# Slice weights with logits two tiles ahead, and dense tiles' levels by exclusive or and minimum

### What is the reference?

```python
# L0 attention: B=4, N=2048, H=8 heads, G=64 slices
sw = jax.nn.softmax((xm @ W_slice.T + b_slice) / temp, axis=-1)
snorm = sw.sum(2)
st = jnp.einsum('bhnc,bhng->bhgc', fx, sw) / (snorm + 1e-05)[..., None]
...
# L3 ffn: 8 heads, 64 keys on each of two sides, top 16 of the pair sums
scores, idx = jax.lax.top_k(sim, PK_TOPK)
index = (idx0[..., :, None] + idx1[..., None, :]).reshape(b, n, HEADS, PK_TOPK * PK_TOPK)
score = (scores[0][..., :, None] + scores[1][..., None, :]).reshape(b, n, HEADS, PK_TOPK * PK_TOPK)
final_scores, pk_idx = jax.lax.top_k(score, FINAL_TOPK)
...
k = jnp.einsum('bnhk,bnhkd->bnhd', kv_scores, keys_table[ind])
v = jnp.einsum('bnhk,bnhkd->bnhd', kv_scores, values_table[ind])
# then causal attention of q on k, v, and Wo
```

### What does the change do?

In the slice weights the logits get three buffers in place of two, and the weights, maxima and sums four; TensorE makes the logits of tile t+2 ahead of the wait for tile t, and ScalarE copies out the transposes of tile t-2 where it copied those of t-1. The transposes' buffers stay two.

In the dense tiles the 128 x 2048 comparison of key numbers with the chosen numbers, the 128 x 2048 multiplication by the counts, and the sums over 16 places become: packed whole numbers (32 times the key number, plus 31, less the count), one 128 x 2048 exclusive or with 32 times each key's number, and minima over the 16 places, the last of them with 31. The grid is read as int16 where it was bfloat16. `least` and the sign of `lift` follow the new code; `fold_keys` makes its constants once.

```diff
         read_back(nc, A, h, swT, ow)
 
 
+SRING, LRING = 4, 3
+
+
 def slice_weights(nc, A, h, ident, ones, swT, raw):
     with Scope(nc, "pw") as s0:
         hn = s0.sb("hn", [P, NT, D])
...
             with Scope(nc, "pb") as u:
                 haug = u.sb("haug", [P, TPB, D + 1])
                 hTt = u.sb("hTt", [D + 1, 2, CH])
-                top, tot = u.sb("top", [P, 2, HD]), u.sb("tot", [P, 2, HD])
-                sw = u.sb("sw", [P, 2, HD, GS])
+                top, tot = u.sb("top", [P, SRING, HD]), u.sb("tot", [P, SRING, HD])
+                sw = u.sb("sw", [P, SRING, HD, GS])
                 T = u.ps("T", [D, CH])
-                L2 = [u.ps(f"L{i}", [P, HD, GS]) for i in range(2)]
+                L3 = [u.ps(f"L{i}", [P, HD, GS]) for i in range(LRING)]
                 X2 = [u.ps(f"X{i}", [P, CJ, P]) for i in range(2)]
                 M = u.ps("M", [P, CJ, D + 1])
                 copied, turned, fetched = u.sem("copied"), u.sem("turned"), u.sem("fetched")
...
 
                     def logits(t):
                         pe.wait_ge(fetched, t // 4 + 1)
-                        if t >= 2:
-                            pe.wait_ge(lowered, t - 1)
-                        pe.matmul(L2[t % 2][:].rearrange("p h g -> p (h g)"), hTt[:, t // 4 % 2, t % 4 * P:(t % 4 + 1) * P],
+                        if t >= LRING:
+                            pe.wait_ge(lowered, t - LRING + 1)
+                        pe.matmul(L3[t % LRING][:].rearrange("p h g -> p (h g)"), hTt[:, t // 4 % 2, t % 4 * P:(t % 4 + 1) * P],
                                   wf[:], start=True, stop=True).then_inc(made, 1)
 
                     turn(0)
                     logits(0)
+                    logits(1)
                     for t in range(TPB):
                         if t % 4 == 0 and t + 4 < TPB:
                             turn(t // 4 + 1)
-                        if t + 1 < TPB:
-                            logits(t + 1)
+                        if t + 2 < TPB:
+                            logits(t + 2)
                         pe.wait_ge(ready, t + 1)
                         if t >= 2:
                             pe.wait_ge(kept, t - 1)
-                        flat = sw[:, t % 2].rearrange("p h g -> p (h g)")
+                        flat = sw[:, t % SRING].rearrange("p h g -> p (h g)")
                         for c in range(CJ):
                             pe.matmul(M[:, c, :], flat[:, c * P:(c + 1) * P], haug[:, t, :], start=(t == 0 and c == 0),
                                       stop=(t == TPB - 1), skip_group_check=True)
...
                         if t % 4 == 0 and t + 4 < TPB:
                             fetch(t // 4 + 1)
                         act.wait_ge(lowered, t + 1)
-                        act.activation(sw[:, t % 2], sw[:, t % 2], ACT.Exp).then_inc(expd, 1)
-                        if t >= 1:
-                            keep(t - 1)
+                        act.activation(sw[:, t % SRING], sw[:, t % SRING], ACT.Exp).then_inc(expd, 1)
+                        if t >= 2:
+                            keep(t - 2)
+                    keep(TPB - 2)
                     keep(TPB - 1)
 
                 @block.vector
                 def _(dve):
                     def lower(t):
                         dve.wait_ge(made, t + 1)
-                        dve.tensor_reduce(top[:, t % 2], L2[t % 2][:], AX, ALU.max)
+                        dve.tensor_reduce(top[:, t % SRING], L3[t % LRING][:], AX, ALU.max)
                         dve.drain()
-                        if t >= 2:
-                            dve.wait_ge(flipped, t - 1)
-                        dve.tensor_tensor(sw[:, t % 2], L2[t % 2][:], bc(top[:, t % 2], GS), ALU.subtract).then_inc(lowered, 1)
+                        if t >= SRING:
+                            dve.wait_ge(flipped, t - SRING + 1)
+                        dve.tensor_tensor(sw[:, t % SRING], L3[t % LRING][:], bc(top[:, t % SRING], GS), ALU.subtract).then_inc(lowered, 1)
 
                     lower(0)
                     for t in range(TPB):
                         if t + 1 < TPB:
                             lower(t + 1)
                         dve.wait_ge(expd, t + 1)
-                        dve.tensor_reduce(tot[:, t % 2], sw[:, t % 2], AX, ALU.add)
+                        dve.tensor_reduce(tot[:, t % SRING], sw[:, t % SRING], AX, ALU.add)
                         dve.drain()
-                        dve.reciprocal(tot[:, t % 2], tot[:, t % 2])
+                        dve.reciprocal(tot[:, t % SRING], tot[:, t % SRING])
                         dve.drain()
-                        dve.tensor_tensor(sw[:, t % 2], sw[:, t % 2], bc(tot[:, t % 2], GS), ALU.mult).then_inc(ready, 1)
+                        dve.tensor_tensor(sw[:, t % SRING], sw[:, t % SRING], bc(tot[:, t % SRING], GS), ALU.mult).then_inc(ready, 1)
                     dve.wait_ge(flipped, TPB)
                     dve.tensor_copy(raw[:, b], M[:])
 
...
 TILES = KEYS * KEYS // P
 COPIES = TOPK * GQ // QUADS
 GOT, RING = 4, 5
-ABSENT = 99.0
+ABSENT = float(TOPK)
 HIGH, NARROW = 4, 4
 WIDE_CELLS = HIGH * TOPK
 CELLS = WIDE_CELLS + (TOPK - HIGH) * NARROW
...
         with Scope(nc, "l3k") as s:
             wsim, iota = s.sb("wsim", [P, G2 * KEYS]), s.sb("iota", [P, TOPK, TOPK], BF16)
             wq, wo = s.sb("wq", [P, HEADS, 2 * D]), s.sb("wo", [P, HEADS, D])
-            mask, lanes = s.sb("mask", [P, P]), s.sb("lanes", [P, KEYS, TOPK], BF16)
+            mask, lanes = s.sb("mask", [P, P]), s.sb("lanes", [P, KEYS, TOPK], I16)
             sel, counts = s.sb("sel", [P, TILES, P], BF16), s.sb("counts", [P, 2, TOPK], BF16)
             push, least = s.sb("push", [P, P], BF16), s.sb("least", [P, 1])
             fold_keys(nc, A, ident, wsim, iota, wq, wo, mask, lanes, sel, counts, push, least)
             mix_heads(nc, A["l3_table"], h, hT, ident, ones, wsim, iota, wq, wo, mask, lanes, sel, counts, push,
                       least)
+
+
+I16, CODES = mybir.dt.int16, 2 * TOPK
 
 
 def fold_keys(nc, A, ident, wsim, iota, wq_all, wo_all, mask, lanes, sel, counts, push, least):
...
         def _(pool):
             pool.iota(iota_i[:], [[0, TOPK], [1, TOPK]], base=0, channel_multiplier=0)
             pool.drain()
-            pool.iota(lanes_i[:], [[1, KEYS], [0, TOPK]], base=0, channel_multiplier=0)
+            pool.iota(lanes_i[:], [[CODES, KEYS], [0, TOPK]], base=0, channel_multiplier=0)
             pool.drain()
             pool.iota(down_i[:], [[-1, TOPK]], base=int(ABSENT), channel_multiplier=0).then_inc(counted, 1)
             pool.drain()
...
         def _(dve):
             dve.tensor_copy(sel[0:D].rearrange("p t (j k) -> p (t j) k", j=2), bm(ident[0:D, 0:D], 2 * TILES))
             dve.tensor_scalar(push[:], ident[:], -APART, None, ALU.mult)
-            dve.memset(least[:], ABSENT + 1.0)
+            dve.memset(least[:], ABSENT + 1.0 - 2 * (CODES - 1))
             dve.tensor_copy(sel[D:P].rearrange("p t (j k) -> p (t j) k", j=2), bc(ident[D:P, D:P], KEYS))
             dve.wait_ge(counted, 1)
             dve.tensor_copy(iota[:].rearrange("p a b -> p (a b)"), iota_i[:])
...
         best, where = u.sb("best", [P, QUAD, 2, TOPK]), u.sb("where", [P, QUAD, 2, TOPK], U32)
         whereb, partb = u.sb("whereb", [P, 2, QUAD, TOPK], BF16), u.sb("partb", [P, 2, QUAD, TOPK], BF16)
         pair, pair2 = u.sb("pair", [P, CELLS]), u.sb("pair2", [P, CELLS])
-        hot = u.sb("hot", [P, 2 * KEYS * TOPK], BF16)
+        hot, code = u.sb("hot", [P, 2 * KEYS * TOPK], BF16), u.sb("code", [P, 2, TOPK], I16)
         final, pos = u.sb("final", [P, 2, QUAD, TOPK]), u.sb("pos", [P, QUAD, TOPK], U32)
         part, side = u.sb("part", [P, 2, QUAD, TOPK], U32), u.sb("side", [P, 2, QUAD, TOPK])
         rowf, row = u.sb("rowf", [P, QUAD, TOPK]), u.sb("row", [P, RING, QUAD, TOPK], U32)
...
 
             def lift(k):
                 act.wait_ge(levelled, k + 1)
-                act.activation(V[:], S[:, 3 * CH:] if k in second else DX[:], ACT.Relu, bias=least[:], scale=-1.0).then_inc(lifted, 1)
+                act.activation(V[:], S[:, 3 * CH:] if k in second else DX[:], ACT.Relu, bias=least[:], scale=1.0).then_inc(lifted, 1)
 
             def grow(k):
                 act.wait_ge(crossed, k + 1)
...
                     dve.drain()
 
             def rank(t, half):
-                grid = hot[:].rearrange("p (s k a) -> p s k a", s=2, k=KEYS)
+                grid = hot[:].bitcast(I16).rearrange("p (s k a) -> p s k a", s=2, k=KEYS)
 
                 def along(x):
                     return x.unsqueeze(2).broadcast_to((P, 2, KEYS, TOPK))
...
                 chosen = hot[:, 0:CELLS]
                 if half == 0:
                     dve.tensor_scalar(chosen, pair[:], -FAR, None, ALU.is_equal)
-                    dve.tensor_copy(whereb[:, :, t, :], where[:, t])
+                    dve.tensor_scalar(code[:], where[:, t], float(CODES), float(CODES - 1), ALU.mult, ALU.add)
                     dve.drain()
```

(15 more changed lines are left out.)

### What does the profiler show before the change?

How to read it: one execution, slowest core, us unless ns; L and a number is a source line. 1 busy time by engine, 2 the same in 40 slices (tenths; PEclk the granted TensorE clock), 3 DMA queues, 4 the chain that set the end, 5 groups by cost and what they waited for, 6 DMA issues and landing times.

```text
span 12959.4 us, 138826 instructions
## 1 busy us (share of the span) xinstructions
PE 9536.3 (74%) x38494; PEld 5062.0 (39%) x38494; DVE 8974.7 (69%) x22927; ACT 6737.3 (52%) x14115; POOL 6986.4 (54%) x5848
## 2 busy tenths in 40 slices
PE   1556467656655666358888888888888888888887
PEld 1334122222223113224444445454544444454545
DVE  2332699979983884677777777777776777777771
ACT  0111344435431002147677777777776777777773
POOL 3000278857760000057776676777677767667771
PEclk9755678878775777579999999999999999999996
DMA  0000133323320000022221222222222212222220
GB/s 20 7 15 3 45 118 127 126 81 125 119 100 6 12 13 9 2 57 63 55 65 53 62 57 60 56 61 57 58 59 56 62 54 63 54 60 58 61 56 20
DMA packets 538605, 723.55 MB, mean 56 GB/s; under 512 B 412866, under 2 KB 420593, under 8 KB 503386
## 3 DMA queue, kind: packets, MB, share of 16 engines
q1 hardware_dynamic: 369418, 376.55, 9.5%
q0 software_dynamic: 168448, 338.54, 9.1%
HBM read 697.87 MB, written 8.42 MB: 55 GB/s over the span
## 4 chain that ended last, share of the span: by engine, by line
PE 28%; DVE 12%; ACT 7%; issue 5%; DVEq 4%; POOL 2%; ACTq 0%; DMA 0%; POOLq 0%
PE l3m_O L2545 6%; PE l3m_acc L2574 5%; PE l3m_S L2528 4%; PE l3m_DX L2564 3%; PE l3m_T L2535 3%; POOL l3m_got L2470 2%; PE l3m_S L2564 2%; ACT l3m_spread L2670 2%; DVEq L2858 2%; ACT l3m_prob L2699 1%; DVE l3m_nmax L2942 1%; DVE l3m_hot L2862 1%; DVE l3m_hot L2859 1%; PE l3m_T L2495 1%; PE l3m_DX L2565 1%
## 5 line engine op out<-in xcount | busy, mean ns | idle before, releaser
L2470 POOL DMA_INDIRECT l3m_got<-in_l_table,l3m_row x5120 | 5074.7, 991 | 2116.7 <-issue 1536.7
L2670 ACT ACTIVATE l3m_spread<-l3m_got,l3m_weight 128x128 f32<-128x128 f32 x5120 | 1932.0, 496 | 52.6 <-DMA l3m_got<-in_l_table,l3m_row 38.6
L2574 PE MATMUL l3m_acc<-l3m_W,l3m_values 128*128 128x512 f32 x3072 | 1688.8, 632 | 223.5 <-ACT l3m_W L2716 219.0
L1333 POOL TENSOR_TENSOR m_mul<-m_st,m_wide_c 128x2048 f32<-128x2048 f32 x256 | 1158.4, 4525 | 419.4 <-DVE m_st L1606 413.2
L2951 DVE SCALAR_TENSOR_TENSOR tower_h<-l3m_O,l3m_pinv,tower_h 128x64 f32<-128x64 f32 x512 | 145.2, 284 | 1171.9 <-PE l3m_O L2545 1151.7
L2708 ACT ACTIVATE l3m_probT<-l3m_T 128x512 f32<-128x512 f32 (+3 forms) x1280 | 686.9, 537 | 517.3 <-PE l3m_T L2535 509.3
L1399 PE MATMUL m_W<-m_mul,tower_ident 128*128 128x512 f32 (+1 forms) x1536 | 797.5, 637 | 142.7 <-POOL m_mul L1333 87.9
L2545 PEld LDWEIGHTS l3m_O<-l3m_vo_g,l3m_probT 128*128 128x128 f32 x5440 | 745.1, 201 | 283.4 <-ACT l3m_probT L2708 211.3
L2545 PE MATMUL l3m_O<-l3m_vo_g,l3m_probT 128*128 128x64 f32 x5440 | 768.0, 283 | 76.6 <-ACT l3m_probT L2708 75.7
L2535 PEld LDWEIGHTS l3m_T<-tower_ident,l3m_prob 128*128 128x128 f32 x4352 | 544.5, 152 | 695.0 <-issue 509.0
L2699 ACT ACTIVATE l3m_prob<-l3m_S,l3m_nmax 128x128 f32<-128x128 f32 (+15 forms) x512 | 594.9, 1162 | 375.2 <-DVE l3m_nmax L2942 374.4
(11 more groups left out here) (697 smaller groups left out, 20069.2 us busy)
## 6 DMA issues: line engine op xcount, KB each, us to landing
m_wide_c<-l1a_c SPq DMA_DIRECT2D x256, 1024.0 KB, 4.6
l3m_got<-in_l_table,l3m_row POOLq DMA_INDIRECT x5120
l3m_values<-in_l_table SPq DMA_DIRECT2D x288, 256.0 KB
l0i_img<-in_l_x SPq DMA_DIRECT2D x4, 1024.0 KB, 8.7
l2r_x<-l2a_hT SPq DMA_DIRECT2D x8, 512.0 KB, 5.4
qp_inw<-in_q_inw SPq DMA_DIRECT2D x1, 2336.0 KB, 7.9
l_kept<-l0t_xt,l0t_row POOLq DMA_INDIRECT x128, 2.2
l1a_c<-m_listf SPq DMA_DIRECT2D x16, 128.0 KB, 4.9
```

Source lines behind the costliest of these rows:

```text
L1333: pool.tensor_tensor(mul[:, k % 2], st[:, k % 2], wide_c[:, k % CRING], ALU.mult).then_inc(multiplied, 1)
L2470: pool.indirect_dma_start(got[:, unit % GOT, j, :], None, table, bass.IndirectOffsetOnAxis(ap=row[:, unit // QUAD % RING, unit % QUAD, j:j ...
L2574: pe.matmul(acc[:], values[:, tile, :], W[:], start=(tile == 0), stop=(tile == TILES - 1)).then_inc(blended, 1)
L2670: copy = act.activation(spread[:, unit % 2, :, j], got[:, unit % GOT, j, :], ACT.Copy, scale=weight[:, g % RING, t, j:j + 1])
```

### How fast was the old version?

| quantity | value |
|---|---|
| time, median of 3 runs | 12950.54 us (12926.1 to 12970.47) |
| the profiled execution, its own time | 12961.09 us |
| its span in the trace | 12959.4 us |
| TensorE (PE) busy | 9536.3 us, 74% |
| VectorE (DVE) busy | 8974.7 us, 69% |
| ScalarE (ACT) busy | 6737.3 us, 52% |
| GpSimd (POOL) busy | 6986.4 us, 54% |
| slice weights, 372 to 885 us | four batches of 124, 125, 125 and 130 us |
| last layer's schedule | from about 5540 us to the end |

### What was predicted before the run?

It took TensorE to set the slice weights' pace after the change, and about half of VectorE's dense-tile saving to lie on the chain that ended last: 12950 - 150 - 70 = 12730 us, range 12610 to 12860 us.

### Did it help?

The edit saved 2.5% of the run time.

The changed kernel took 12623.31 us (median of 4 runs, 12596.43 to 12633.32) against 12944.35 us before (median of 4 runs, 12926.1 to 12970.47): a ratio of 0.9747, with a 95% interval of 0.9724 to 0.9771, or 321 us less between the medians. The profiled execution took 12596.43 us and spans 12594.7 us; it is the fastest of the four, and the one of before (12961.09 us) lies above its median, so the two traces lie 365 us apart, some 40 us more than the medians.

The account below looks back on a forecast made before the run.

Parts of the forecast that it names:

- both mechanisms: Slice weights: VectorE finishes tile t+1 while TensorE works on tile t; dense tiles: the 1.225 us multiplication goes.
- both terms: Savings subtracted from 12950 us: 150 us in the slice weights and 70 us in the dense tiles.
- 150 us: Slice weights: 2.6 us saved for each of 64 tiles, 166 us, less the filling of four batches.
- step that TensorE needs 4.5 us a tile, and 5.1 us with the turns: Slice weights: TensorE sets the pace at 4.5 us, about 4.8 with its share of turns, 5.1 with a short stall.
- the 16 us taken off for filling the four batches: Slice weights: filling four batches lowers the saving from 166 us to 150 us.
- 200 us less work: Dense tiles: VectorE saves about 1.05 us in each of 192 tiles, 200 us.
- 0.25 us for the added subtraction: Dense tiles: a small added subtraction costs VectorE some 0.25 us a tile, an estimate.
- The way to end slower: Dense tiles: int16 at half rate, exclusive or 1.1 us and minima some 0.8 us more; 13015 us, chance of slower 0.04.
- The step that failed: Dense tiles: about half of VectorE's 200 us lies on the last chain; TensorE takes back a third of 100, leaving 70 us.

### Why was the prediction right, and where its sizes were off?

The time fell by 321 us to 12623.31 us, where 220 us to 12730 us were forecast. The direction and both mechanisms held, and both terms were too small, so that the time lies only 13 us inside the lower end of the range, 12610 us.

The main cause is the slice weights. TensorE and VectorE took turns, 7.71 us a tile: VectorE takes the maxima of tile t+1 before it divides tile t, and TensorE issued the logits of tile t+1 only behind its wait for tile t-1. With this part alone the kernel took 12762.71 us against 12964.98 us, 205 us less by the ratio of the runs, and its last batch was done 190 us sooner. The prediction put 150 us there. Its step that TensorE needs 4.5 us a tile, and 5.1 us with the turns, was mis-sized: it added durations from the first start to the last end, and a row of matmuls overlaps its ends with the next group's start. In a row the groups of a tile start again after 4.16 us, and a batch takes 81 to 83 us in place of 130. The 0.34 us a tile are 22 us over 64 tiles. The other step was the 16 us taken off for filling the four batches: from the copy that opens a batch to its first sums it took 12.0 us before (366.39 to 378.39) and 11.8 us after (365.40 to 377.17), so nothing was to be taken off. The two, 38 us, account for nearly all of the 40 us between 150 and 190. That the order was the cause is shown by two runs: with all the new buffers but the old order the last batch ended at 883.1 us, against 883.5 us in the old kernel; with the new order and three buffers of logits, but the old two buffers of weights, it ended at 744.9 us, against 689.1 us with all of it.

In the dense tiles the price on VectorE held: it was forecast as 200 us less work and measured as 198 us, because the int16 exclusive or took 1225 ns and the minima the times of the bfloat16 sums (median 426 ns in both kernels). The prediction's 0.25 us for the added subtraction had no row behind it; it measured 0.18 us. The way to end slower, int16 at half of bfloat16's rate, is refuted by these rows. The Trainium skill, page "VectorE: DVE Perf Modes", section "What auto-detection actually checks", says that an operation with two sources takes its doubled mode, 2×_1P, if every tensor is 16-bit with unit step. The trace agrees for int16: 2048 elements took 1225 ns, about what 1024 elements of float32 took in another two-source operation of this kernel (1213 ns).

The step that failed is the one from VectorE's time to the end: that about half of it lies on the chain that ended last, of which TensorE should take back a third, so 70 us. With the new dense tiles alone the kernel took 12825.18 us against 12964.98 us, by the ratio 134 us less (106 to 161): about two thirds of VectorE's 198 us, not a third. In the chain's share, a whole per cent of a span of 12959 us stands for 130 us, so 1% for the multiplication was no measure of a half. The better reading was the step, the stretch from one tile's reduction for the attention's row maxima to the next: in the trace of before the 180 steps with a dense tile took 14.28 us, of which VectorE was busy for about 12 us and waited for other engines only 0.88 us. There VectorE sets the pace: 207 us came off these steps, and the others grew by 36 us. An added operation of 1.225 us in each of the 192 dense tiles cost 136 us (99 to 173); the same operation in 192 gathered tiles, where VectorE waits 2.6 us a step, cost about 8 us (at most 45), and between these two kernels, timed on one chip, lie 129 us. So it is the step that decides what a microsecond of VectorE is worth. In the steps that grew, VectorE waited 32 us longer, nearly all of it for TensorE: TensorE did take something back, as forecast, but about a sixth of the 207 us and not a third. The steps add up to 171 us where 134 us (106 to 161) were timed; they come from one execution of each kernel, and such sums scatter by about 25 us.

### What carries over to other kernels?

When two engines wait for each other in turn, look first at whether the slower one issues the work that feeds the other ahead of its own wait; here extra buffers brought nothing while the order stood, and then brought the rest. In a schedule of unlike steps, price an engine's saving by the steps it is made in: where that engine hardly waits, most of it counts (134 of 198 us here, and 136 of 235 us), and where it waits, little (about 8 of 235 us). The engine's mean busy share, or a rounded share of the chain, does not tell the two apart. For the pace of matmuls in a row take differences of starts, not sums of durations.

### What did the runs show of the hardware?

In the slice weights TensorE went at the pace of the lower of its two clock levels, 1.2 and 2.4 GHz, before and after the change, but for short stretches; so the gain does not come from the clock. The four transposes of a tile show the pace, from their start to that of the next group. In the changed kernel there are 0.85 us (592.14 to 592.99 us) at a granted clock of 0.50, with TensorE busy almost throughout, and 0.44 us (397.24 to 397.68 us) in a stretch at 1.00, into which TensorE came from 1.47 us of idling (up to 396.30 us); 52 of the 64 transposes have 0.85 us. The rows, and the windows (busy us and instructions of PE, PEld, DVE, ACT and POOL, then granted clock, DMA share, GB/s):

```profile
397.24 0.61 PE L485 MATMUL pb_X<-tower_ident,pb_sw 128*128 128x128 f32 x4
397.68 1.70 PE L466 MATMUL pb_L<-pw_wf,pb_hTt 65*128 65x512 f32 x2
...
592.14 1.06 PE L485 MATMUL pb_X<-tower_ident,pb_sw 128*128 128x128 f32 x4
...
592.99 1.91 PE L466 MATMUL pb_L<-pw_wf,pb_hTt 65*128 65x512 f32 x2
```

```profile
397.20:397.70 0.50, 0.50 (x7) 0.50 (x7) 0.50 (x2) 0.06 (x1) 0.00 (x0) 1.00 0.00 0
...
590.00:602.00 12.00, 11.52 (x41) 8.45 (x40) 8.42 (x15) 3.44 (x6) 0.00 (x0) 0.50 0.00 0
```

In the first batch the granted clock can't be taken as it stands. By the windows of the kernel before, the first batch had 1.00 and the second 0.53, between the two levels and near the lower one:

```profile
380.00:490.00 110.00, 65.41 (x207) 43.05 (x207) 41.66 (x73) 17.90 (x30) 0.00 (x0) 1.00 0.00 0
505.00:620.00 115.00, 67.23 (x214) 44.30 (x213) 44.53 (x78) 19.13 (x32) 0.00 (x0) 0.53 0.00 0
```

Yet both went at 7.71 us a tile, and in the first batch, too, the transposes have 0.85 us (403.30 to 404.15 us). In the changed kernel's first batch the transposes at 387.26 us have 0.85 us and those at 397.24 us 0.44 us, and the windows around both show 1.00. A 1.00 that goes with both paces points to the record of the clock, not to the starts, as what misleads there.
